# One list for the first batch and the first turn, loads in another order, and the last batch's copies and norm divided

**Trace summary.** One profiled execution on the slowest core, in us unless ns is written; L12 is line 12 of the kernel. 1 busy time (PEld: TensorE's weight loads), 2 busy tenths in 40 slices (PEclk: granted clock), 3 DMA queues, 4 the chain that ended last, 5 costly groups with the idle time before them and its releaser, 6 DMA issues.

```text
span 676.3 us, 10609 instructions
## 1 busy us (share of the span) xinstructions
PE 592.5 (88%) x3554; PEld 412.1 (61%) x3554; DVE 508.8 (75%) x1309; ACT 403.2 (60%) x987; POOL 161.9 (24%) x172
## 2 busy tenths in 40 slices
PE   2958599998999899998999999998999989997854
PEld 2655467756766667756766667656776656755532
DVE  3874798688976888688966998688966978466345
ACT  1542588177943788177943788087844787158703
POOL 3064205210251205310242006300351002520000
PEclk9969799999999999999999999999999999998987
DMA  8800030001200030001200020002010020000000
GB/s 314 303 1 32 1 125 1 1 1 38 105 1 0 1 142 1 1 0 44 98 1 1 16 96 32 1 2 73 37 32 1 16 94 1 1 1 0 2 16 16
DMA packets 13542, 27.97 MB, mean 41 GB/s; under 512 B 1136, under 2 KB 9904, under 8 KB 12464
## 3 DMA queue, kind: packets, MB, share of 16 engines
q1 hardware_dynamic: 13488, 27.29, 11.3%
HBM read 25.09 MB, written 2.20 MB: 40 GB/s over the span
## 4 chain that ended last, share of the span: by engine, by line
PE 54%; DVE 25%; issue 11%; ACT 4%; POOL 4%; DMA 1%; SPq 0%; DVEq 0%; POOLq 0%; ACTq 0%
PE bank L653 7%; PE bank L848 6%; PE bank L863 6%; PE bank L877 5%; PE bank L907 5%; PE bank L744 4%; PE bank L702 3%; PE bank L767 3%; PE bank L680 3%; DVE negmax L1465 3%; DVE hmax L1540 3%; PE bank L645 2%; DVE hid L1533 2%; PE bank L936 2%; DVE q_stats L1236 1%
## 5 line engine op out<-in xcount | busy, mean ns | idle before, releaser
L573 POOL TENSOR_TENSOR decay<-decay,cb 128x512 f32<-128x512 f32 x32 | 52.5, 1659 | 189.0 <-DVE cb L1347 188.9
L1127 ACT ACTIVATE pbuf<-bank,negmax 128x256 f32<-128x256 f32 x192 | 88.8, 478 | 10.9 <-DVE negmax L1465 8.5
L1465 DVE TENSOR_REDUCE negmax<-bank 128x4 f32<-128x1024 f32 x48 | 58.6, 1221 | 21.3 <-PE bank L848 20.0
L1065 ACT ACTIVATE qbuf<-bank,k_shift,k_rstd 128x512 f32<-128x512 f32 x16 | 12.4, 776 | 101.1 <-DVE k_shift L1247 101.1
L1137 ACT ACTIVATE pbuf<-bank 128x512 f32<-128x512 f32 x96 | 57.6, 600 | 16.9 <-PE bank L863 16.3
L863 PE MATMUL bank<-ident,pbuf 128*128 128x128 f32 x384 | 61.7, 283 | 6.0 <-ACT pbuf L1127 2.8
L1307 DVE SCALAR_TENSOR_TENSOR conv<-bank,cols,conv 128x255 f32<-128x255 f32 (+1 forms) x144 | 60.5, 474 | 3.2 <-ACT conv L1002 3.1
L863 PEld LDWEIGHTS bank<-ident,pbuf 128*128 128x128 f32 x384 | 41.6, 142 | 30.8 <-issue 18.1
L848 PE MATMUL bank<-kT,qT 64*128 64x256 f32 x384 | 54.4, 402 | 0.7 <-ACT pbuf L1127 0.3
L680 PE MATMUL bank<-xnT,w_in 128*128 128x256 f32 x192 | 51.8, 405 | 0.0
L877 PE MATMUL bank<-pbuf,vals 128*64 128x256 f32 x384 | 49.9, 388 | 1.6 <-ACT pbuf L1137 1.5
(11 more groups left out here) (203 smaller groups left out, 1269.8 us busy)
## 6 DMA issues: line engine op xcount, KB each, us to landing
dta_all<-dta_scratch SPq DMA_DIRECT2D x8, 1024.0 KB, 4.7
head_all<-head_scratch SPq DMA_DIRECT2D x8, 512.0 KB, 5.6
x_sb<-in_x SPq DMA_DIRECT2D x8, 256.0 KB, 4.4
c_sb<-in_ctx SPq DMA_DIRECT2D x8, 256.0 KB, 6.0
out<-y_out SPq DMA_DIRECT2D x8, 256.0 KB, 2.2
w_in<-in_in_proj_t SPq DMA_DIRECT2D x1, 1288.0 KB, 6.9
pbuf<-in_w_gate_t SPq DMA_DIRECT2D x1, 1024.0 KB, 13.8
hbuf<-in_w_up_t SPq DMA_DIRECT2D x1, 1024.0 KB, 13.7
```

The source lines that it names most:

```text
L573: pool.tensor_tensor(segment(decay, u), segment(decay, u), cb[:, 2 * c * P:(2 * c + 1) * P][:, None, :].to_broadcast([P, 4, P]), ALU.mult) ...
L1127: last = act.activation(prob[:, n % 2, t, :], score_banks(b, n // 2)[:, n % 2, t * TOKENS:(t + 1) * TOKENS], ACT.Exp, bias=negmax[:, n, t: ...
L1465: dve.tensor_reduce(negmax[:, 2 * p:2 * p + 2, :], score_banks(b, p)[:, :, :].rearrange("p h (t j) -> p h t j", t=NT), op=ALU.max, axis=AX ...
```

**Timings so far.**

| What | Before |
|---|---|
| median of 3 runs | 679.58 us |
| profiled execution, its span | 678.06 us, 676.3 us |
| busy: PE, VectorE (DVE), ScalarE (ACT), GpSimd (POOL) | 592.5, 508.8, 403.2, 161.9 us |
| first PE transpose starts; power for the first norm ready | 11.98 us; 7.90 us |
| store of the step sizes of batch 0 issued; broadcast issued | 23.33 us; 27.82 us |
| PE's longest wait after that: xn of batch 1, ended at | 78.2 us |
| HBM read | 25.09 MB |

**Computes.**

```python
x = x + mamba(_layernorm(x))            # input x + mamba2: in_proj, conv of 4 taps, silu, scan over tokens,
                                        # gate by silu(z), rms norm, out_proj
x = x + xattn(_layernorm(x), ctx_1024)  # 12 heads of 64, q and k layer-normed, 256 keys from the context
x = x + ffn(_layernorm(x))
def ffn(x):                             # weights ternary: clip(round(w / mean|w|), -1, 1)
    g = act_quant(x) @ weight_quant(w_gate).T      # act_quant: rounded to 127 steps of the row's maximum
    u = act_quant(x) @ weight_quant(w_up).T
    h = square(relu(g)) * u
    return act_quant(h) @ weight_quant(w_down).T
```

**Patch.** FIRST now names each step with its batch (`m3@1`) and holds the steps of batch 0 and those of turn 1 that belong to batch 1 or to batch 0's heads, mixed in one list per engine. The setup of ScalarE and VectorE is a step (`wi`) that stands inside the list. w_in is loaded second, and the spread of batch 0 is issued ahead of the three FFN weights. ORDER and LAST are reordered in places. In the last batch, odd heads' probabilities are copied by VectorE, with a second bank (A2) for odd heads from 5 on, and residual, norm, rounding, transposes and copies of the FFN's input are done for each token tile by itself (steps with x and y). Of ORDER and of parts of the lists only a part is shown.

```diff
             return A01 if b == BATCH - 1 and p % 2 else C01
+
+        def turned_bank(b, n):
+            return A2 if b == BATCH - 1 and n % 2 and n >= 5 else C2
 
...
 
         ORDER = {
-            "pe": ("mx4-1 ht2-1 mx5-1 hs2-1 ht3-1 m9a-1 hw0-1 ht4-1 hs3-1 hw1-1 ht5-1 m9b-1 m13-1 m15a-1 ht6-1 "
-                   "hs4-1 ht7-1 hw2-1 hw3-1 m15b-1 ht8-1 hs5-1 ht9-1 m18a-1 hw4-1 ht10-1 m18b-1 ht11-1 k3 hw5-1 "
+            "pe": ("mx4-1 ht1-1 mx5-1 hs2-1 ht2-1 hw0-1 ht3-1 m9a-1 ht4-1 hs3-1 ht5-1 m13-1 m9b-1 hw1-1 hs4-1 ht6-1 "
...
         FIRST = {
-            "pe": ("m3 k3 m5 mx0 mx1 k5 m12 mx2 mx3 mx4 mx5 k5b m9a m13 m9b m15a k9 m15b w3 m18a m18b m23a m23b m22 "
-                   "k11 k11b q3 q5 q5b q9").split(),
-            "act": ("m4 m7 k4 ma0 ma1 m12 ma2 mh0 ma3 mh1 ma4 mh2 ma5 w0 m10a mh3 w1 mh4 k7 md0 w2 mh5 md1 k8 md2 "
-                    "m10b k10 md3 m21a m21b q4 k10c k12a q7 q8 k12b q10 q10c w7").split(),
-            "dve": ("m0 k0 m2 k2 m6 mn2 mn3 mn4 mn5 mn6 mn7 mn8 mn9 mn10 mn11 mn12 mn13 m7a mn14 mn15 m7b k6 m7c "
-                    "m8a m8b mi0 m8c mi1 m10a k6b mi2 m10b k7 m10c m11a wf k8 m16 ms0 mi3 m14 mi4 ms1 mi5 ms2 m17c "
-                    "ms3 m17a m11b m17b w3 k10 m19a m20a m19b m20b w4 m22 m24 q0 q2 q6 q6b q7 q8 q10").split(),
-            "pool": ("m1 k1 k6 k7 mp0 mp1 mc0 mp2 mp3 mc1 m21 m3 m22 q2 q1 q6 q7").split(),
+            "pe": ("m3@0 m5@0 mx0@0 mx1@0 mx2@0 k3@0 m12@0 mx3@0 k5@0 mx4@0 mx5@0 m9a@0 k5b@0 m13@0 m9b@0 m15a@0 "
+                   "m15b@0 m18a@0 m18b@0 m23a@0 w3@0 m23b@0 m22@0 k9@0 k11@0 q3@0 q5@0 q5b@0 k11b@0 q9@0 m3@1 m5@1 "
+                   "mx0@1 hs0@0 mx1@1 mx2@1 m12@1 ht0@0 hs1@0 mx3@1").split(),
+            "act": ("m4@0 wi@0 m7@0 ma0@0 ma1@0 ma2@0 m12@0 k4@0 ma3@0 mh0@0 ma4@0 mh1@0 mh2@0 ma5@0 m10a@0 md0@0 "
+                    "md1@0 md2@0 mh3@0 mh4@0 m10b@0 mh5@0 w0@0 md3@0 k7@0 w1@0 w2@0 m21a@0 k8@0 m21b@0 k10@0 k10c@0 "
+                    "q4@0 k12a@0 w7@0 w8@0 q7@0 q8@0 k12b@0 q10@0 m4@1 q10c@0 m7@1 w9@0 ma0@1 ma1@1 he0@0 he1@0").split(),
+            "dve": ("m0@0 m2@0 wi@0 k0@0 m6@0 mn2@0 mn3@0 mn4@0 mn5@0 mn6@0 mn7@0 mn8@0 mn9@0 mn10@0 mn11@0 mn12@0 "
+                    "k2@0 mn13@0 mn14@0 mn15@0 m7a@0 m7b@0 m7c@0 wf@0 m8a@0 mi0@0 m16@0 m8b@0 k6@0 m8c@0 m10a@0 "
+                    "mi1@0 m10b@0 m10c@0 mi2@0 ms0@0 ms1@0 k6b@0 ms2@0 ms3@0 m14@0 mi3@0 m11a@0 mi4@0 m11b@0 mi5@0 "
+                    "k7@0 m17c@0 m17a@0 m17b@0 m19a@0 m20a@0 m19b@0 k8@0 m20b@0 k0@1 w3@0 m0@1 m22@0 m24@0 q0@0 "
+                    "k10@0 q2@0 w4@0 w5@0 q6@0 q7@0 q6b@0 q8@0 m2@1 w6@0 q10@0").split(),
+            "pool": ("m1@0 k1@0 k6@0 m3@0 mp0@0 mp1@0 mc0@0 mp2@0 mp3@0 mc1@0 k7@0 m21@0 m22@0 q1@0 q6@0 q2@0 q7@0").split(),
         }
 
...
-                   "hb@6 m18b@7 o2a@6 m23a@7 o2b@6 m22@7 m23b@7 k5b@7 k11@7 k11b@7 k9@7 q3@7 f3@6 q5@7 f50@6 f51@6 "
-                   "q5b@7 f52@6 q9@7 f53@6 hs0@7 f11a@6 ht0@7 hs1@7 ht1@7 hs2@7 hw0@7 ht2@7 f13a@6 ht3@7 hs3@7 "
-                   "ht4@7 hs4@7 ht5@7 hw1@7 ht6@7 hs5@7 ht7@7 hw2@7 ht8@7 hw3@7 ht9@7 ht10@7 f11b@6 ht11@7 hw4@7 "
-                   "hw5@7 hr@7 hb@7 f13b@6 o2a@7 o2b@7 f3@7 f50@7 f51@7 f52@7 f53@7 f11a@7 f11b@7 f13a@7 f13b@7").split(),
...
+            "pe": ("ht1@6 mx4@7 mx5@7 ht2@6 hs2@6 ht3@6 m9a@7 hw0@6 ht4@6 hs3@6 ht5@6 m9b@7 hw1@6 ht6@6 hs4@6 ht7@6 "
+                   "hw2@6 hw3@6 ht8@6 m13@7 hs5@6 ht9@6 m15a@7 hw4@6 m15b@7 k3@7 ht10@6 m18a@7 ht11@6 k5@7 hr@6 "
+                   "m18b@7 hw5@6 hb@6 m23a@7 o2a@6 m22@7 o2b@6 m23b@7 k5b@7 k11@7 k11b@7 q3@7 f3@6 k9@7 f50@6 q5@7 "
+                   "q5b@7 f51@6 f52@6 f53@6 q9@7 f11a@6 hs0@7 f13a@6 hs1@7 ht0@7 ht1@7 hs2@7 ht2@7 hw0@7 ht3@7 "
+                   "f11b@6 hs3@7 ht4@7 ht5@7 hs4@7 hw1@7 ht6@7 hs5@7 ht7@7 ht8@7 ht9@7 hw2@7 hw3@7 ht10@7 ht11@7 "
+                   "hw4@7 hw5@7 hr@7 hb@7 f13b@6 o2a@7 o2b@7 f3x@7 f50@7 f51@7 f3y@7 f52@7 f53@7 f11a@7 f11b@7 "
+                   "f13a@7 f13b@7").split(),
...
+            "dve": ("q7@6 q6b@6 f12b@5 m6@7 q8@6 f14@5 mn2@7 mn3@7 mn4@7 mn5@7 mn6@7 mn7@7 mn8@7 q10@6 mn9@7 mn10@7 "
+                    "mn11@7 mn12@7 mn13@7 hx0@6 mn14@7 m7a@7 mn15@7 m7b@7 k2@7 m7c@7 hx1@6 m8a@7 m8b@7 m8c@7 hx2@6 "
+                    "m10a@7 ms0@7 mi0@7 ms1@7 hx3@6 mi1@7 mi2@7 m10b@7 m10c@7 m16@7 mi3@7 m11a@7 hx4@6 mi4@7 ms2@7 "
+                    "mi5@7 ms3@7 m14@7 hx5@6 m11b@7 m17c@7 m17a@7 m17b@7 m19a@7 hd@6 m20a@7 m19b@7 hm@6 m20b@7 "
+                    "hu0@6 hu1@6 hu2@6 m22@7 k6@7 k6b@7 o3@6 f0@6 m24@7 q0@7 k7@7 q2@7 k8@7 f2@6 f4@6 k10@7 q6@7 "
+                    "q6b@7 f50@6 q7@7 f2s@6 f51@6 q8@7 f6@6 f6b@6 q10@7 f52@6 f10a@6 f53@6 f12a@6 hx0@7 hx1@7 f7@6 "
+                    "hc1@7 f7b@6 hx2@7 f10b@6 hc3@7 f12b@6 hx3@7 hx4@7 hc5@7 hx5@7 hc7@7 hc9@7 hd@7 hc11@7 hm@7 "
+                    "hu0@7 hu1@7 hu2@7 f14@6 o3x@7 f0x@7 f2x@7 o3y@7 f4x@7 f0y@7 f2y@7 f50@7 f4y@7 f51@7 f2s@7 f6@7 "
+                    "f52@7 f6b@7 f53@7 f7@7 f7b@7 f10a@7 f10b@7 f12a@7 f12b@7 f14@7").split(),
...
                 sp_.dma_start(head_all[:, :, :], head_scratch.partition_broadcast(P)).then_inc(head_spread[0], 16)
 
             load_x(0)
+            sp_.dma_start(w_in[:, :, :], in_proj_t.rearrange("(k p) n -> p k n", p=P)).then_inc(s_win, 16)
             for dst, src in ((cols[:, :], cols_in), (rows[:, :], rows_in)):
                 sp_.dma_start(dst, src).then_inc(s_par, 16)
-            sp_.dma_start(w_in[:, :, :], in_proj_t.rearrange("(k p) n -> p k n", p=P)).then_inc(s_win, 16)
             load_c(0)
             sp_.dma_start(w_k[:, :, :], wk_in.rearrange("(k p) n -> p k n", p=P)).then_inc(s_wk, 16)
-            for dst, src, sem in ((w_q, wq_in, s_wqry), (w_out, out_proj_t, s_wout), (w_v, wv_in, s_wv)):
+            for dst, src, sem in ((w_out, out_proj_t, s_wout), (w_q, wq_in, s_wqry), (w_v, wv_in, s_wv)):
                 sp_.dma_start(dst[:, :, :], src.rearrange("(k p) n -> p k n", p=P)).then_inc(sem, 16)
+            spread(0)
             for dst, src, k, sem in ((raw_gate, w_gate_t, ND, s_gate), (raw_up, w_up_t, ND, s_up), (raw_down, w_down_t, NF, s_down)):
                 sp_.dma_start(dst.rearrange("p (k n) -> p k n", k=k), src.rearrange("(k p) n -> p k n", p=P)).then_inc(sem, 16)
             sp_.dma_start(w_o[:, :, :], wo_in.rearrange("(k p) n -> p k n", p=P)).then_inc(s_wo, 16)
...
             def f1(b):
                 inverse_root(f_var, f_rstd, at(f_norm, b, 2 * NT + 2), f_rs)
 
+            def half_root(t):
+                def step(b):
+                    pool.wait_ge(*at(f_norm, b, 4 * (t + 1)))
+                    pool.tensor_tensor(f_rstd[:, t:t + 1], f_var[:, t:t + 1], minus_half[:, 0:1], ALU.pow).then_inc(f_rs[0], 1)
+                return step
...
+                    elif b < BATCH - 1:
+                        pe.wait_ge(*at(probT_ready, b, n))
+                    elif n == 5:
+                        pe.wait_ge(*at(hqT_ready, b - 1, 2))
+                    elif n < 5:
+                        pe.wait_ge(*(at(probT_ready, b, (n + 1) // 2) if n % 2 else at(probT_by_dve, b, n // 2)))
                     else:
-                        pe.wait_ge(*at(probT_ready, b, n))
+                        pe.wait_ge(*(at(probT_by_dve, b, n // 2) if n % 2 else at(probT_ready, b, n // 2)))
+                    bank = turned_bank(b, n)
                     for j in range(NT):
                         for t in range(NT):
-                            last = pe.transpose(C2[:, j * TOKENS + t * P:j * TOKENS + (t + 1) * P],
+                            last = pe.transpose(bank[:, j * TOKENS + t * P:j * TOKENS + (t + 1) * P],
                                                 prob[:, n % 2, t, j * P:(j + 1) * P], ident[:, :])
                     last.then_inc(probT_psum[0], 1)
                 return step
 
...
                 def step(b):
-                    pe.wait_ge(*at(probT_ready, b, 2 * p + 2))
+                    if b < BATCH - 1:
+                        pe.wait_ge(*at(probT_ready, b, 2 * p + 2))
+                    else:
+                        pe.wait_ge(*at(probT_ready, b, p + 1))
+                        pe.wait_ge(*at(probT_by_dve, b, p + 1))
                     if p >= 2:
                         pe.wait_ge(*at(o_copied, b, p // 2))
...
+                    if t == 1 and b == BATCH - 1:
+                        pe.wait_ge(*at(prob_ready, b, QHEADS))
+                    bank = A1 if t == 1 and b == BATCH - 1 else C3
                     for k in range(NQ):
-                        last = pe.matmul(C3[:, t * DIM:(t + 1) * DIM], oT[:, k, t * P:(t + 1) * P], w_o[:, k, :],
+                        last = pe.matmul(bank[:, t * DIM:(t + 1) * DIM], oT[:, k, t * P:(t + 1) * P], w_o[:, k, :],
                                          start=(k == 0), stop=(k == NQ - 1))
                     last.then_inc(attn_psum[0], 1)
...
             def f3(b):
                 pe.wait_ge(*at(fq_ready, b, 1))
 
-                if b < BATCH - 1:
```

(157 more changed lines are left out.)

19 lines of the change are left out of this document (6 added, 13 removed), and 50 rows, old and new, of tables (LAST, ORDER).

**Predicted.** PE was taken as the bound, busy 592.5 of 676.3 us and nearly never idle in the middle, so gains lie at the ends: 3 + 5 + 2.5 + 1.5 = 12 us from 679.6 gives 667.5 us, range 662 to 674.

**Outcome.** The kernel now needs 2.9% less time.

The changed kernel took 659.02 us in the median of 4 runs (657.95 to 660.11), the kernel before 679.66 us beside it; the ratio is 0.9711 with a 95% interval of 0.9691 to 0.9732. The gain is 20.6 us. The forecast was 667.5 us, a gain of 12 us, and the lower end of its range was 662 us.

What follows compares the result with a forecast made beforehand.

Steps and rivals of the forecast that it cites:

- the middle: The lists of the six middle turns: same work, only changed neighbours; given nothing, with 2 us of uncertainty either way.
- the head: First batch and first turn: 3 us from an earlier first normalisation plus 5 us from 20 to 90 us.
- the tail: Last batch, from 640 us: 2.5 us from working by halves plus 1.5 us from copies moved to VectorE.
- early start: Kernel start: normalisation ahead of the context statistics and w_in issued second, so PE's first transpose comes sooner; 3 us.
- rest of the head: 20 to 90 us: weight sums, step sizes' broadcast and next batch's normalisation moved; 5 us of the 20 us idle.
- ScalarE's weight sums: Head: three sums, 1.9 us each, move from between tanh, gates and decays to behind those; part of the 5 us.
- step sizes that are no longer queued behind the FFN weights: Head: the broadcast, at 27.82 us after a store issued at 23.33, no longer waits behind FFN weights; part of 5 us.
- the normalisation of batch 1 moved ahead of the weight clipping: Head: the next batch's normalisation, awaited by PE at about 76 us, moves ahead of the clipping; part of the 5 us.
- the case against itself: FFN weights land too late, holding attention buffers and ScalarE's queue; middle loses a microsecond per turn: 683 us; slower 0.06.
- norm by tiles: Last batch, norm's power to first gate matmul: first tile needs about 60% of each step, starts after first output projection; 2.5 us.
- shared copies: Last heads, ScalarE busy 17.6 of 20 us: six copies of about 0.6 us go to idle VectorE; 1.5 us.

**Why the direction was right and the size was wrong.**

The forecast was 667.5 us with a range of 662 to 674; the kernel took 659.0 us. It was right that the time is won at the two ends and not in the middle. The sum failed because both ends were sized too small: the head (the first batch and the first turn) was given 8 us and gave 11.8, the tail (the last batch) was given 4 us and gave 7.6, by the profiled executions of the two kernels.

**The main cause is the head.** The store of batch 0 is issued at 148.0 us and not at 159.8: 11.8 of the 18.0 us between the two profiled executions. With the old lists and loads of the head put back into the changed kernel, it took 674.7 instead of 658.6 us on the same chip, 16.1 us more. The two numbers measure different things. The kernel with the old head put back is not the kernel before: it issues its store of batch 0 at 163.3 us, 3.5 us behind the kernel before. Of these, 1.1 us are a later first transpose (13.04 against 11.98 us), 0.7 us lie between it and the first step sizes, where eight key products took 3.89 and not 3.09 us, 0.5 us between these and the step sizes of batch 1, and 1.2 us between those and the output of batch 0, which the new middle lists run in 70.9 us behind the old head (69.7 us in the kernel before). Another 1.6 us is the difference between two executions of the changed kernel (148.0 and 146.4 us). So 16.1 us is the price of taking the head out of the changed kernel, and the parts below do not add up to the whole gain when they are priced in that way: with the old head put back, all that the middle and the tail leave is 3.1 us (677.8 against 674.7), where the traces show 6.2.

**The early start was given 3 us and measured 6.1; this is the step that failed most clearly.** The prediction saw that VectorE took the context statistics ahead of the first normalisation and counted from the time at which the root of the variance was there (7.9 us). It took that time as given. It was itself late: the setup waited for GpSimd's constants until 4.84 us and stood ahead of the statistics of x, whose data the changed kernel takes up at 3.71 us. With both moved back, PE began at 6.7 instead of 12.0 us. With the early start (w_in second included) put into the old head, the kernel took 668.6 instead of 674.7 us, so the lead reached the end.

**The rest of the head was given 5 us.** From the kernel with the early start in the old head to the changed kernel it is 10.0 us (668.6 to 658.6); against the kernel before, what is left of the 11.8 us is 5.7. The size is near for the pair, but its place is only in part the one that the prediction named. It counted on ScalarE's weight sums out of the way of the gates and decays, on step sizes that are no longer queued behind the FFN weights, and on the normalisation of batch 1 moved ahead of the weight clipping. At equal work PE is 5.3 us ahead at its start, and when it takes up the queries of batch 0 it is 8.0 us ahead with eight value products of 2.7 us still to do: 5.3 us again, so up to there weight sums and broadcast kept the lead and did not add to it. The other 6.7 us come between the queries and the step sizes of batch 1 (88.80 and 76.78 us, with the same work done by then). There the wait for the normalised queries fell from 3.65 to 1.43 us, because the value products stand in it, and the wait for the normalisation of batch 1 from 2.77 us to nothing. This is read from the two traces; no run takes it out by itself. The prediction had named the second of these waits. The table of the kernel before calls it PE's longest behind the broadcast, but the waits that ended at 38.95 us (3.90 us) and at 73.51 us (3.65 us) were longer. The normalisation was not held by clipping either: before, one clipped weight was ahead of it, now there are two. Its statistics moved, from 75.1 to 48.8 us.

**The clock is a part of this that the sum did not have.** The 32 matmuls from the transposes of batch 1 to its step sizes kept PE busy for 8.3 us at a mean granted clock of 0.69 before, behind the waits of 3.65 and 2.77 us, and for 5.6 us at 1.00 in the changed kernel. The changed kernel gives 1.7 us of this back in the queries of batch 0, which took 7.09 and not 5.40 us.

**The order of the loads had no price in the trace of before.** With the loads alone in the old order the changed kernel took 665.0 us, 6.4 us more. Its first scan began 5.9 us late: VectorE stood 4.5 us for the broadcast of the step sizes, because 8 KB took 8.9 us to land behind the weights, and 1.4 us came from w_in, for which PE waited 2.2 us and which belongs to the early start. In the kernel before nobody waited for the broadcast: the first scan came at 33.99 us, after the data. The new list needs the data at 27 us, and only the new loads have it there. The other way round, the new loads in the old lists took 681.1 against 678.0 us, since ScalarE waited 5.7 us for weights to sum. The prediction had this as the case against itself, FFN weights that land too late for their sums and hold ScalarE's queue, at 683 us; it was real, and the changed list, with the sums behind the decays, is what keeps it away.

**The tail was given 4 us and the trace shows 7.6.** The norm by tiles was sized at 2.5 us and measured 3.9 (662.5 us with the norm of the last batch whole again, against 658.6). The prediction had both parts of it, a start after the first half of the output projection and about 60% of each step. The start alone is 2.5 us: the first tile's residual is added at 632.78 us, and the projection ends at 635.27. From that addition to the first gate matmul one tile needed 5.1 us and both together 7.0, so 74%. Together 2.6 us are left of the 7.1 between the projection and the first gate matmul, and some of the difference is lost again before the last store. The shared copies were sized at 1.5 us; the traces show 2.1 us from the last batch's first scores on, 0.6 us of it moved work. Another 1.7 us lie ahead of the first scores, from batch 5's output on (76.7 us before, 75.0 after), where the projections and the FFN of the last two batches are reordered, a term that the prediction did not have. Copies and reordering were not separated: with all copies on ScalarE and one bank the kernel took 666.0 us, but 3.4 us of that were a wait which that kernel's own list had made, so its 7.4 us are not their price.

**The middle was given nothing, with 2 us either way,** and it lost 1.4 us over five batches. With PE busy 359 of 379 us there, a change of neighbours had little to give.

The range allowed 5.5 us more than the forecast gain of 12. Head and tail were short by 3.8 and 3.6 us in the traces, both the same way.

**What to carry to other kernels.**

When a list puts a step earlier, ask for each of its inputs when it lands, and move the loads with it; an input that nobody waits for today is the next wait. In this kernel the new lists without the new loads gave up 6.4 us, and the loads without the lists made it 3 us slower. At a kernel's start follow the chain back to the first byte that lands, past setup work that nothing needs yet: the 6.4 us won there were 6.1 us at the end. Where PE waits for a chain on other engines, look for products that are due soon and put them into the wait (the traces show this here, no run isolates it). And where the last unit of work has two halves, start the first half's chain inside the operation that makes the second.

**What the runs showed of the hardware.**

A small store waits for what is queued before it. The 8 KB of step sizes landed after 1.4 us when they were stored ahead of the FFN's weights, after 4.5 us in the kernel before, and after 8.9 us in the changed kernel with the old order of loads, where they were stored earlier, at 19.50 us, behind the FFN's and the output weights. The broadcast that needed them was issued only then, at 28.43 us, against 18.96 us in the changed kernel.

GpSimd and VectorE lengthen each other. In the kernel before, VectorE's clip of the gate weights ran beside GpSimd's sum of squares (timeline, both engines):

```profile
54.11 2.18 DVE L1210 TENSOR_SCALAR pbuf<-pbuf 128x2048 f32<-128x2048 f32 x1
```

```profile
53.62 1.58 POOL L589 TENSOR_TENSOR dta_all<-dta_all 128x512 f32<-128x512 f32 x1 [6.91 <-ACT dta_all L1051]
55.28 1.59 POOL L591 TENSOR_TENSOR dta_all<-dta_all 128x256 f32<-128x256 f32 x1
```

In the changed kernel, where they do not meet, the clip took 1.23 us and the two sums 1.26 and 0.73 us. From the start of the first sum to the end of the second it is 3.25 against 2.07 us. Little of this was paid: PE waited 0.2 us for the sums, since its output projection ran until then. The Trainium skill, SBUF — State Buffer, section "SBUF: two separate sides", says that the port pair which VectorE and GpSimd share is taken as an exclusive lock for a whole instruction, and the loser waits. The rows agree.

PE's first matmuls run at half their later rate: with the early start put into the old head, eight mixer products took 3.71 us at 10.18 us, and sixteen of the same kind 3.70 us at 18.96 us. The end of that phase differs between executions: the eight key products between them took 2.82 us in this one and 4.37 us in an execution of a kernel with the same list on PE, while the granted clock in the profile reads 1.00 for both stretches. Between these two executions the step sizes differ by 2.1 us (18.20 and 20.25 us), so one profiled execution can't price a change of 2 us in the head.

Later on the granted clock can differ between executions of one kernel too. The first eight gate and up matmuls of the last batch ran at a granted clock of 0.50 in the kernel before, behind a wait of 5.9 us, where two of them took 1.06 us. In the changed kernel, behind a wait of 1.5 us, the first seven ran at 0.53 in one execution and at 1.00 in another, where two took 0.59 us.
